# The rest of the aggregate written to two PSUM banks, its upper halves copied by ScalarE

**Profiler page.** The page is one execution under the profiler, slowest core; times in us unless marked ns, Lnnn a source line. Parts: engine busy times, 40 slices in busy tenths (PEclk is TensorE's granted clock), DMA queues, the critical chain, the costliest instruction groups (busy, mean ns, idle before and its releaser), DMA issues.

```text
span 373.8 us, 7416 instructions
## 1 busy us (share of the span) xinstructions
PE 273.5 (73%) x2632; PEld 180.9 (48%) x2632; DVE 298.7 (80%) x1034; ACT 218.0 (58%) x260; POOL 250.6 (67%) x256
## 2 busy tenths in 40 slices
PE   0579494289719989699639991998559876859890
PEld 0348484267405945297316850496218633525450
DVE  2478888998886898969896888779896888884855
ACT  1398997997991298937895498824811230130502
POOL 2005777887777787777777787778777777777500
PEclk9998778579877967899958997699959989869997
DMA  7998739972792317951894434142412351442502
GB/s 288 409 403 293 256 127 336 362 261 51 244 347 64 109 43 280 341 155 52 266 295 150 107 101 111 51 109 85 128 49 55 104 161 53 113 128 83 142 15 56
DMA packets 34924, 63.39 MB, mean 170 GB/s; under 512 B 4929, under 2 KB 21569, under 8 KB 34882
## 3 DMA queue, kind: packets, MB, share of 16 engines
q1 hardware_dynamic: 19138, 42.87, 32.2%
q0 software_dynamic: 7680, 15.74, 15.4%
q10 hardware_dynamic: 8064, 4.27, 3.9%
HBM read 58.66 MB, written 4.19 MB: 168 GB/s over the span
## 4 chain that ended last, share of the span: by engine, by line
DVE 60%; PE 23%; issue 8%; DMA 3%; ACT 3%; DVEq 2%; SPq 0%
PE bank L540 16%; DVE perm_t L1065 5%; DVE agg L800 5%; DVE stats L1180 4%; DMA raw<-in_adj_t 3%; DVE tops L980 3%; DVE rest L1161 3%; DVE z L1175 3%; DVE lowest L1167 2%; PE bank L563 2%; DVE high L918 2%; DVE perm L960 2%; DVE near L808 2%; DVE near L982 2%; DVE mean_var L1183 1%
## 5 line engine op out<-in xcount | busy, mean ns | idle before, releaser
L384 POOL DMA_INDIRECT rows<-in_table,index x240 | 248.6, 1036 | 100.8 <-issue 60.6
L540 PE MATMUL bank<-perm_t,agg 128*128 128x512 bf16 x128 | 55.6, 434 | 48.1 <-DVE rank L951 37.2
L515 PE MATMUL bank<-bits,perm 128*128 128x128 bf16 x512 | 60.5, 223 | 2.9 <-DVE perm L960 2.9
L516 PE MATMUL bank<-high,perm 128*128 128x128 bf16 x512 | 60.5, 223 | 0.0
L540 PE MATMUL bank<-perm_t,rest 128*128 128x512 bf16 x128 | 55.1, 431 | 0.0
L669 ACT ACTIVATE mask<-raw 128x2048 bf16<-128x2048 int32 x28 | 53.5, 1909 | 1.8 <-ACT z L701 1.8
L540 PE MATMUL bank<-perm_t,lowest 128*128 128x512 bf16 x128 | 54.5, 426 | 0.0
L671 ACT ACTIVATE mask<-mask 128x2048 bf16<-128x2048 bf16 x28 | 53.5, 1910 | 0.9
L515 PEld LDWEIGHTS bank<-bits,perm 128*128 128x128 bf16 x512 | 51.3, 100 | 4.8 <-DVE perm L960 2.8
L516 PEld LDWEIGHTS bank<-high,perm 128*128 128x128 bf16 x512 | 51.3, 100 | 0.1
L540 PEld LDWEIGHTS bank<-perm_t,agg 128*128 128x128 bf16 x128 | 13.8, 108 | 69.4 <-issue 49.4
(11 more groups left out here) (131 smaller groups left out, 523.7 us busy)
## 6 DMA issues: line engine op xcount, KB each, us to landing
raw<-in_adj_t SPq DMA_DIRECT2D x32, 1024.0 KB, 8.1
xt_in<-in_x_t SPq DMA_DIRECT2D x8, 512.0 KB
x_in<-in_x SPq DMA_DIRECT2D x8, 512.0 KB
rows<-in_table,index POOLq DMA_INDIRECT x240, 3.6
out<-z ACTq DMA_DIRECT2D x15, 256.0 KB, 2.7
z<-in_x_first SPq DMA_DIRECT2D x1, 512.0 KB, 11.1
cst<-in_const ACTq DMA_DIRECT2D x1, 324.5 KB, 5.2
out<-z SPq DMA_DIRECT2D x1, 256.0 KB, 2.8
```

The costliest lines, as they stand in the source:

```text
L384: pool.indirect_dma_start(dst, None, table, bass.IndirectOffsetOnAxis(ap=idx, axis=0)).then_inc(done, 16)
L515: nc.tensor.matmul(dst, weights, bits[:, t, :, 0:GB], start=(t == 0), stop=False)
L516: last = nc.tensor.matmul(dst, weights, high[:, t, :], start=False, stop=(t == T - 1))
L540: last = nc.tensor.matmul(aggt_ps[h][:, :], part, turned, start=(r == 0 and k == 0), stop=(complete and r == tiles[-1] and k == 2))
```

**Old kernel.**

| | before |
|---|---|
| time, median of 3 runs | 375.31 us (374.3 to 375.72) |
| the profiled execution, time | 375.61 us |
| its span | 373.8 us |
| VectorE (DVE) busy | 298.7 us (80%) |
| TensorE (PE) busy | 273.5 us (73%) |
| GpSimd (POOL) busy | 250.6 us (67%) |
| ScalarE (ACT) busy | 218.0 us (58%) |
| chain that ended last, by engine | DVE 60%, PE 23%, issue 8%, DMA 3%, ACT 3% |

**Computes.**

```python
pri = -jnp.arange(N)                                   # the first S = 25 neighbours by index
vals, idx = jax.lax.top_k(jnp.where(A != 0, pri, -inf), S)
feats = jnp.where((vals > -inf)[..., None], jax.vmap(lambda x, i: x[i])(X, idx), -inf)
agg = feats.max(axis=2)
agg = jnp.where((degree <= S)[..., None], jnp.maximum(agg, 0.0), agg)
out = relu(jnp.concatenate([X, agg], -1) @ W + b)      # X: (8, 1024, 128), W: (256, 128)
return layernorm(X + out)
```

**Patch.** In steps 1 to 7 VectorE writes the rest into banks 0 and 1 (three instructions in place of two, since a bank holds four of the eight tiles), once the bits of a later graph have been copied out of these banks. ScalarE copies the upper halves of both banks into the upper halves of `rest`. VectorE makes the low part as bank less copied half, in two instructions in place of one. The pieces of the last graph, after the loop, keep the old functions.

```diff
+        rest_ps = [banks[i][:, :].rearrange("p (t c) -> p t c", c=C) for i in range(2)]
@@ turn_agg (TensorE)
                     pe.wait_ge(s_lo, n + 1 + group)
+                    pe.wait_ge(s_middle, min(n + 1, B - 1))
@@ ScalarE
+            def copy_middle(n):
+                act.wait_ge(s_rest_ps, n + 1)
+                for i in range(2):
+                    ins = nc.scalar.copy(uppers(rest[:, 4 * i:4 * i + 4, :]), uppers(rest_ps[i]))
+                ins.then_inc(s_middle, 1)
@@ step (ScalarE)
                     copy_first_rows(n - 1)
+                if not first:
+                    copy_middle(n - 1)
                 if n + 3 < B:
                     make_mask(n + 3, [2, 3])
@@ VectorE
+            def rest_to_banks(step, n, side):
+                agg = aggs[:, side]
+                wait(v, s_turned, 2 * n)
+                v.wait_ge(s_bits, 3 * min(n + 4, B))
+                v.wait_ge(s_row, min(n + 3, B))
+                for scalar, i, j in ((floor[:, bass.ds(n, 1), 0], 0, 1), (low[:, bass.ds(n, 1)], 1, 4),
+                                     (low[:, bass.ds(n, 1)], 4, 8)):
+                    made = step(v.scalar_tensor_tensor(out=rest_ps[i // 4][:, i % 4:i % 4 + j - i, :], in0=agg[:, i:j, :],
+                                                       scalar=scalar, in1=uppers(agg[:, i:j, :]),
+                                                       op0=ALU.max, op1=ALU.subtract))
+                step.settle(made)
+                v.sem_inc(s_rest_ps, 1)
+
+            def low_from_banks(n):
+                v.wait_ge(s_middle, n + 1)
+                for i in range(2):
+                    ins = v.tensor_tensor(lowest[:, 4 * i:4 * i + 4, :], rest_ps[i], uppers(rest[:, 4 * i:4 * i + 4, :]),
+                                          ALU.subtract)
+                ins.then_inc(s_lo, 1)
@@ step_of (VectorE)
-                    rested = split_rest(step, n - 1, 1 - side)
+                    rest_to_banks(step, n - 1, 1 - side)
                 if not late:
                     classify(step, n + 2)
...
-                    split_low(step, rested)
+                    low_from_banks(n - 1)
```

More of the change, by code:

```diff
@@ L306, in gnn_kernel @@
         s_distance = sem("distance_made")
+        s_rest_ps = sem("rest_in_its_banks")
+        s_middle = sem("middle_part_copied")
         s_turned = sem("agg_turned")
```

**Predicted.** VectorE was taken to bound the kernel where the change acts. Added work 2.8 us, the bits wait 0.6 and the copy waits 2.4 made 5.8 us; less about 2, +3.8 us gave 379.1 us, range 376.2 to 381.8.

**After the run.** Run time went up by 0.91%.

The changed kernel takes 377.73 us (377.14 to 380.79, 4 runs) where the kernel before takes 374.81 us (373.91 to 375.72, 4 runs, those of the table above among them). The ratio is 1.0091, with a 95% interval of 1.0055 to 1.0128: slower by about 3.4 us by the ratio (2.1 to 4.8), 2.9 us by the medians. It was forecast slower, at 379.1 us.

The account below looks back on a forecast made before the run.

Parts of the forecast that it names:

- VectorE bounds the kernel there: Around the rest and low part: VectorE is 60% of the chain that ended last and runs without a pause.
- ScalarE's copies stop VectorE: Steps 6 and 7, nothing between rest and low part: VectorE stands still about 1.2 us each, 2.4 us in the sum.
- about 0.4 us a step of added work: Rest and low part, seven steps: shorter instructions 0.14 us, third piece and wait before telling ScalarE 0.25 us; 2.8 us over all.
- a wait of 0.6 us for the bits to leave the banks: Before the rest: it waits until the bits have left the banks, about 0.6 us in one step, nothing in most others.
- where time comes back: Step 7, where VectorE already waits 0.75 us for gathered rows and GpSimd is near its pace: about 2 us off.
- The way to no loss: Gathers beside the low part: if no longer held up and setting the pace, some 0.6 us a step return, near 375 us.

**Why the prediction came out right, and which step of it failed.**

The main cause of the loss is the hand-over to ScalarE in the last two pipeline steps, 6 and 7. The changed kernel writes the rest (what the aggregate's upper half leaves over) to PSUM banks, ScalarE copies the upper halves of it out, and VectorE then makes the low part (the remainder) from the banks and these copies. In steps 6 and 7 VectorE has no other work between writing the rest and making the low part, so it stands still for 1.44 us in each of the two, and from the start of the rest to the end of the low part each takes 1.61 us longer than before. With the change in these two steps alone the kernel was 0.92% slower (0.55 to 1.29), as much as with the whole change (0.91%). With the whole change but the rest made earlier in these steps, so that ScalarE copied under other work, it was 0.26% slower (0.00 to 0.53); the same order on the kernel before made it 0.16% faster, not told apart from nothing.

- That VectorE bounds the kernel there, so that added waits reach the end: right for the last two steps, which together took 2.94 us longer in the traces (60.36 to 63.30 us). In step 7 the delay reaches the end by way of the turn product, the TensorE product that puts the aggregate back in order, which needs the low part.
- The forecast had ScalarE's copies stop VectorE about 1.2 us in each of the last two steps. Right in kind, a little low, as it took 1.12 us for two copies from plain copies out of a bank: the two copies of upper halves took 1.32 us, and the wait was 1.44 us.
- The forecast had about 0.4 us a step of added work (0.14 from shorter instructions, the rest an estimate). In the traces the stretch from the start of the rest to the end of the low part grew by 0.46 us in step 3 (5.00 to 5.46 us). Right for steps 1 to 5. In steps 6 and 7 only 0.17 us came on top of the wait, as the two together were 1.61 us.
- The forecast had a wait of 0.6 us for the bits to leave the banks, in one step. It was 0.94 us, in one step. Right in kind.
- The step that failed is where time comes back. The forecast took about 2 us off, because VectorE waited 0.75 us for gathered rows in step 7 and GpSimd was close to its own pace. That wait did not shrink: it was 0.95 us after the change. It lies beside the path, too: later in the step VectorE waits 4.49 us for the second half of the turn product, before the change and after. With the rest made earlier on the kernel before, the wait for the rows was 5.22 us and the kernel no slower. Most of the time came back in steps 1 to 5, where VectorE waits for the second half of the turn product: in steps 3 to 5 that wait fell from 2.1 to 2.3 us to 1.5 to 1.7 us, as fewer of that half's matmuls ran at the lower level of TensorE's clock (in step 3, 9 of 24 in place of 13). With the change in steps 1 to 5 alone the kernel lost 1.1 us (0.3 to 2.0) of some 3.2 us of added work and waits (5 times 0.46 and 0.94). A plain delay of 0.72 us in each of these steps, with neither banks nor ScalarE, cost 1.2 us of 3.6.
- So the total came out near in part by luck. What was added in the traces is 6.5 us (3.2 and twice 1.61) against 5.8 in the forecast; by the measured 3.4 us some 3.1 of it came back, against 2. The two misses cancel in part, and the time came back from a place that the forecast did not name.
- The way to no loss was that a low part with an operand in a bank holds up GpSimd's gathers less. The mechanism was there, its effect on the time was not. The forecast put 0.6 us a step on it, without a working. Gathers that began beside the low part took 1.96 to 1.97 us in steps 1 to 5 of the kernel before, and 0.94 and 0.95 us in steps 6 and 7 of the changed one. GpSimd's busy time fell by 3.9 us over the kernel (250.6 to 246.7), but its waits for VectorE's signals grew from 2.7 to 7.4 us, and the time did not follow.

What is not settled: the two parts measured alone add up to more than the whole, and the intervals are too wide to say whether that is an effect. Why TensorE's clock rises sooner when the half begins later is open as well.

**What to carry to other kernels.**

On the busiest engine, a hand-over of an intermediate to another engine and back costs about its full length where nothing independent lies between the two halves (here two waits of 1.44 us, and 2.94 us lost in these steps). So check the first and last steps of a pipeline, where the work that covers it in the middle may be missing. Moving the producer ahead of independent work took most of the loss away here (0.91% to 0.26%). A delay of the busiest engine need not cost its length where it waits for another engine later in the step (here 1.2 us of 3.6).

**What the runs showed of the hardware.**

A ScalarE copy of every second bf16 of a bank into every second bf16 of SBUF, 128x512, took 0.73 us (0.727 to 0.741, 14 copies); an f32 copy of the same count out of a bank took 0.62 us (0.566 to 0.628, 16 copies).

GpSimd's issue of an indirect gather, which reads its index from SBUF, is held up by a VectorE instruction with two operands in SBUF, about until that instruction ends. In step 3 of the kernel before, a gather that began at 177.83 us, beside this low part with both operands in SBUF, took 1.97 us:

```profile
177.76 1.22 DVE L1167 TENSOR_TENSOR lowest<-rest 128x1024 bf16<-128x1024 f32 x1
```

GpSimd's timeline in step 6, kernel before. The long gather, at 298.82 us, began beside the rest, which also has two operands in SBUF (298.71 to 299.85 us), and not beside the low part from 299.89:

```profile
297.57 0.94 POOL L384 DMA_INDIRECT rows<-in_table,index  x1 [0.30 <-issue]
298.82 1.86 POOL L384 DMA_INDIRECT rows<-in_table,index  x1 [0.30 <-issue]
300.98 0.96 POOL L384 DMA_INDIRECT rows<-in_table,index  x1 [0.30 <-issue]
```

Kernel after, where the low part runs from 300.80 us with one operand in a bank, and the gather at 301.12 beside it is not held up:

```profile
299.87 0.94 POOL L387 DMA_INDIRECT rows<-in_table,index  x1 [0.30 <-issue]
301.12 0.94 POOL L387 DMA_INDIRECT rows<-in_table,index  x1 [0.30 <-issue]
302.37 0.95 POOL L387 DMA_INDIRECT rows<-in_table,index  x1 [0.30 <-issue]
```

Before, a gather of 1.96 or 1.97 us began beside the low part in each of steps 1 to 5, and one of 1.86 and 1.71 us beside the rest in steps 6 and 7. After, the gathers that began beside the low part of steps 6 and 7 took 0.94 and 0.95 us; in steps 1 to 5 gathers of 1.13 to 1.91 us remain, which began beside the instruction in front of the low part (`high`, two operands in SBUF). The rest still holds a gather up when it is written to a bank: the one that began at 255.89 us, 0.12 us after a piece of it, took 1.31 us. Three gathers that began 0.01 to 0.03 us after such an instruction were not held up: 0.94 us at 93.20, beside the rest from 93.19 us, and 0.94 at 95.69, beside `high` from 95.68, in the kernel before, and 0.95 at 174.37, beside a piece of the rest from 174.34, in the one after.

By the Trainium skill (SBUF — State Buffer, section "Who interferes with whom"), a VectorE instruction with two SBUF inputs contends with a GpSimd instruction that reads SBUF, and one with at most one SBUF input, outside the two-port modes, doesn't. The trace agrees: 1.97 us beside the former, 0.94 beside the latter.

TensorE's clock: in step 3 the same second half of the turn product took 8.16 us (193.03 to 201.19) before and 7.22 us (193.74 to 200.96) after, at the same work, with 13 and 9 of its 24 matmuls slow.
